# Roots of all batches in front of the second half of the first row transfers, and one gather moved behind a rotation

### Which function is being tuned?

```python
def _L0_ffn_ref(x, router_w, w_gate, w_up, w_down):
    logits = xt @ router_w.T
    topk_vals, topk_idx = jax.lax.top_k(logits, TOP_K)
    g = jax.nn.sigmoid(topk_vals)
    g = g / (g.sum(axis=-1, keepdims=True) + 1e-10)
    for e in range(E):
        ge = jnp.sum(jnp.where(topk_idx == e, g, jnp.zeros_like(g)), axis=-1)
        h = jax.nn.silu(xt @ w_gate[e]) * (xt @ w_up[e])
        out = out + ge[:, None] * (h @ w_down[e])
...
x = x + 0.5 * _L0_ffn_ref(_layernorm(x, axis=-1), ...)
x = x + _L0_attn_ref(_layernorm(x, axis=-1), ...)          # rope on q and k, softmax
x = x + 0.5 * _L0_ffn_ref(_layernorm(x, axis=-1), ...)
x = x + 0.5 * _L1_ffn_ref(_layernorm(x, axis=-1), ...)
x = x + _L1_attn_ref(_layernorm(x, axis=-1), ...)
x = x + 0.5 * _L1_ffn_ref(_layernorm(x, axis=-1), ...)
```

### Which lines change?

In the first stage the row transfers of a group are issued in two halves. Behind the first half of group 0 POOL takes the roots of groups 2 and 3. On VectorE the statistics of batches 5, 6 and 7 follow the places of group 0, normalising batches 6 and 7 comes between the choice and the places of group 1, and the split of the experts' weights moves from group 1 to group 2. In the second stage the gather of batch 2 moves on POOL behind the rotation of batch 0, the root of batch 1 and a memset.

```diff
-                    if at := t.after(4):
+                    if (at := t.after(4)) and at.u != 2:
                         norm.gather(pool, at, (0, 1) if at.u == 1 else (0, 1, 2, 3))
...
                             pool.wait_ge(q_filled, low + 1)
+                        norm.gather(pool, t.after(4), (0, 1, 2, 3))
...
-    def scatter(self, pool, g):
+    def scatter(self, pool, g, half):
...
-        for n in range(g * self.M, (g + 1) * self.M):
+        for n in range(g * self.M + half * NT, g * self.M + (half + 1) * NT):
...
                 for g in range(GROUPS):
-                    sorter.scatter(pool, g)
-                    if g + 2 < GROUPS:
-                        sorter.root(pool, g + 2)
+                    for half in range(GROUP):
+                        sorter.scatter(pool, g, half)
+                        if g == 0 and half == 0:
+                            for late in range(2, GROUPS):
+                                sorter.root(pool, late)
...
                 for g in range(GROUPS):
-                    if g + 1 < GROUPS:
-                        sorter.normalise(dve, GROUP * (g + 1))
-                        sorter.normalise(dve, GROUP * (g + 1) + 1)
+                    if g < GROUP:
+                        for k in range(GROUP):
+                            sorter.normalise(dve, GROUP * (g + 1) + k)
                     sorter.choose(dve, g)
-                    if GROUP * (g + 2) < B:
-                        sorter.statistics(dve, GROUP * (g + 2))
+                    if g == 0:
+                        sorter.statistics(dve, 4)
+                    if g == 1:
+                        for k in range(GROUP):
+                            sorter.normalise(dve, 3 * GROUP + k)
                     sorter.positions(dve, g)
-                    if GROUP * (g + 2) < B:
-                        sorter.statistics(dve, GROUP * (g + 2) + 1)
+                    if g == 0:
+                        for u in range(5, B):
+                            sorter.statistics(dve, u)
...
-                    if g == 1:
+                    if g == GROUPS - 2:
                         for k in range(CHUNKS):
```

### Where does the old version spend its time?

The page is one execution under the profiler, slowest core; times in us unless marked ns, Lnnn a source line. Parts: engine busy times, 40 slices in busy tenths (PEclk is TensorE's granted clock), DMA queues, the critical chain, the costliest instruction groups (busy, mean ns, idle before and its releaser), DMA issues. The chain is left out here.

```text
span 1159.0 us, 19009 instructions
## 1 busy us (share of the span) xinstructions
PE 873.0 (75%) x5072; PEld 490.4 (42%) x5072; DVE 794.4 (69%) x2174; ACT 581.5 (50%) x1138; POOL 395.0 (34%) x443
## 2 busy tenths in 40 slices
PE   3117998822588988888989897978899746599867
PEld 3116877611233333333333333326678523256534
DVE  5355664356897979897988788826766568467554
ACT  1103665550266666665666566654445335345456
POOL 2566500077413126161323130305675511111033
PEclk9999999955799999998999899959999969799979
DMA  8512433234442425151424141312233143111133
GB/s 249 117 60 76 136 103 110 89 82 114 115 112 60 116 46 148 43 145 28 115 53 120 38 105 37 143 59 63 81 91 85 47 137 118 58 38 52 36 107 112
DMA packets 128608, 105.54 MB, mean 91 GB/s; under 512 B 23296, under 2 KB 111872, under 8 KB 128256
## 3 DMA queue, kind: packets, MB, share of 16 engines
q1 hardware_dynamic: 120064, 86.94, 27.5%
q0 software_dynamic: 8448, 17.45, 4.7%
HBM read 58.55 MB, written 45.25 MB: 90 GB/s over the span
## 5 line engine op out<-in xcount | busy, mean ns | idle before, releaser
L1305 DVE TENSOR_REDUCE heads_row_max<-heads_ring_ps 128x2 f32<-128x1024 f32 x256 | 311.2, 1221 | 68.0 <-PE heads_ring_ps L1068 66.6
L1227 ACT ACTIVATE heads_prob<-heads_ring_ps 128x1024 f32<-128x1024 f32 x256 | 257.5, 1024 | 155.3 <-PE heads_ring_ps L1049 149.7
L1068 PE MATMUL heads_ring_ps<-heads_kx,heads_qx 64*128 64x512 f32 x512 | 114.1, 445 | 58.1 <-ACT heads_prob L1227 30.5
L1037 PE MATMUL heads_value_ps<-heads_prob,heads_vx 128*32 128x512 f32 x1024 | 147.1, 648 | 5.0 <-ACT heads_prob L1227 4.8
L1049 PE MATMUL heads_ring_ps<-heads_qx,heads_kx 64*128 64x512 f32 x512 | 128.2, 502 | 9.1 <-DVE heads_row_max L1305 9.1
L1049 PEld LDWEIGHTS heads_ring_ps<-heads_qx,heads_kx 64*128 64x128 f32 x512 | 49.7, 194 | 142.9 <-issue 86.0
L2377 POOL DMA_INDIRECT heads_result<-moe_a_sorted_y,moe_a_tables_back x64 | 61.8, 966 | 112.0 <-POOLq L2438 92.6
L1492 POOL DMA_INDIRECT moe_b_sorted_x<-route_xn,route_at_now x64 | 61.9, 968 | 99.5 <-DVE route_at_now L1630 81.7
L1068 PEld LDWEIGHTS heads_ring_ps<-heads_kx,heads_qx 64*128 64x128 f32 x512 | 51.0, 194 | 91.7 <-issue 50.1
L2177 POOL DMA_INDIRECT moe_b_sorted_y<-heads_before,moe_b_expert_place x72 | 69.0, 959 | 35.6 <-issue 23.4
L1869 POOL DMA_INDIRECT moe_a_sorted_x<-sort_xn,moe_a_tables_at x64 | 63.7, 995 | 45.0 <-DVE moe_a_tables_at L1821 26.4
(11 more groups left out here) (349 smaller groups left out, 1873.3 us busy)
## 6 DMA issues: line engine op xcount, KB each, us to landing
heads_qx<-heads_spilled SPq DMA_DIRECT2D x128, 64.0 KB, 2.4
heads_kx<-heads_spilled SPq DMA_DIRECT2D x128, 64.0 KB, 2.4
heads_spilled<-heads_hi SPq DMA_DIRECT2D x48, 128.0 KB
heads_result<-moe_b_sorted_x SPq DMA_DIRECT2D x72, 66.0 KB, 1.9
sort_tile_x<-moe_a_sorted_x SPq DMA_DIRECT2D x72, 64.0 KB, 1.8
moe_a_sorted_y<-sort_tile_y SPq DMA_DIRECT2D x72, 64.0 KB, 1.7
heads_spilled<-heads_lo SPq DMA_DIRECT2D x32, 128.0 KB
ffn_a_result<-moe_b_sorted_y SPq DMA_DIRECT2D x8, 512.0 KB, 4.1
```

The lines of the kernel that those rows point to most:

```text
L1037: last = nc.tensor.matmul(value_ps[32 * j:32 * j + 32, :], vx[at.par][:, c, 4 * g + j, :], prob[2 * (s % 2) + j // 2][:, j % 2, :], start= ...
L1068: last = nc.tensor.matmul(ring_ps[max_turn(at, n) % 3][:, low, :], rows(qx[at.par], head)[:, tile * P:(tile + 1) * P], rows(kx[at.par], he ...
L1227: nc.scalar.activation(prob[n % 4][:], ring_ps[score_turn(now, n) % 3][:], ACT.Exp, scale=float(DH) ** -0.5).then_inc(exp_done, 1)
L1305: nc.vector.tensor_reduce(row_max[:, q, :, slot % 2, tile], ring_ps[max_turn(at, n) % 3][:], AX_X, ALU.max).then_inc(row_max_done, 1)
```

### What were the times without the change?

| | |
|---|---|
| time before, median of 3 | 1162.36 us (1159.82 to 1165.69) |
| profiled execution: its time, its span | 1160.7 us, 1159.0 us |
| busy: PE, DVE, ACT, POOL | 75%, 69%, 50%, 34% |
| mean granted clock of TensorE | 0.919 |
| row transfers of the first stage on POOL (L1869) | x64, 995 ns each, 63.7 us |
| gathers of the second stage on POOL (L2377) | x64, 966 ns each, 61.8 us |
| weight split on VectorE (L2000), x4 | 4.63 us, from 63.77 us |

### What was predicted before the run?

The prediction took the first stage's expert tiles to wait for routing, and routing for small POOL operations behind row transfers. 1162.4 - 30 (first stage) - 3.5 (second stage) = 1129 us, range 1119 to 1140.

### Did it help?

Run time went down by 2.9%.

The changed kernel takes 1127.96 us, the median of 4 runs (1119.44 to 1133.27); the kernel before took 1161.09 us beside it (4 runs, 1157.92 to 1165.69). The ratio is 0.9705 with a 95% interval of 0.9635 to 0.9775: faster by about 33 us. The profiled execution's span went from 1159.0 to 1125.3 us.

The account below looks back on a forecast made before the run.

Parts of the forecast that it names:

- The terms of the 30 us: First stage: shorter VectorE waits for roots and logits start the tile loop near 71 us, nearly all 30 us reaching the end.
- 10 us off VectorE's first wait for roots: First stage: late roots behind eight transfers instead of sixteen, ready at about 39 us instead of 48.95.
- 13.1 us for the second wait: First stage: last roots ready by 41 us, while VectorE still chooses experts, so the whole wait goes.
- 2.7 us for two statistics moved into the rest of the first wait: First stage, VectorE: the last two statistics, 2.7 us together, fill what stays of the first wait.
- 4.2 us for the last logits under the weight split: First stage, VectorE: the 4.63 us weight split covers the 4.18 us wait for the last logits.
- The strongest way to end slower: DMA crowding stretches 72 tiles by 0.5 us each, 36 us in all, about 1165 us; slower had chance 0.02.
- the term of 3.5 us: Second stage: first batch gains about 7 us, but gathers delay the second rotation; cosine product moves from 300.67 to about 297.

### Why was the prediction right, and where a step was off?

**The cause.** The kernel became 33 us faster because the first stage's tile loop starts 29.56 us earlier, at 71.00 us instead of 100.56. The prediction said 30 us and near 71 us. Two runs separate this from the transfers that also end earlier: with the transfers left early and the loop held back to 95.73 us, the kernel took 1155.31 us; with the loop left early and the last group's transfers held back by 10 us, it took 1130.26 us, like the changed kernel (1127.96; the kernel before took 1161.09). The gather of the second stage is not the cause either: with the first stage's change alone the kernel took 1131.33 us.

**The terms of the 30 us.** The prediction added 10 us off VectorE's first wait for roots, 13.1 us for the second wait, 2.7 us for two statistics moved into the rest of the first wait, and 4.2 us for the last logits under the weight split. All four hold in size. With only POOL's order changed, so that the late roots stand behind eight and sixteen transfers, the loop started at 77.23 us, 23.3 us earlier; what was then still missing was 2.6 us of waiting for roots and 4.14 us of waiting for logits.

**An engine that was only 34% busy set the pace.** POOL's small roots, 2 us each, stood behind transfers that hold POOL for 1.26 us apiece. The Trainium skill, in "Perfetto Trace Analysis", section "DMA Instruction — SWDGE (GPSIMD)", says that the profiled interval of such a transfer ends when POOL's processors have written the descriptors, not when the data has moved. The trace agrees: after the last transfer's interval, POOL's next instruction waited a further 1.43 us for the data to land. So the 1.26 us are POOL's own time, 0.96 us busy and 0.30 us between two transfers, and the first late root stood 20.2 us behind the start of sixteen transfers before the change and 10.1 us behind eight after it; reordering POOL's program is what shortens that.

**No crowding.** The strongest way to end slower was that transfers and the tiles' own loads and stores would stretch the tiles by 0.5 us each. They overlap for 41 us now instead of 29, and the loop took 131.28 us instead of 130.87. Over the eight traces of the kernels with and without the change it took 130.7 to 135.1 us, and the longest is that of a kernel whose first stage is the old one.

**The step that was off: the second stage, 3.5 us.** The prediction let the first batch gain 7 us from its rotation and give half of it back, because the same gathers then stand in front of the second batch's rotation. The gain came (the first row maximum 7.7 us earlier from the stage's start), but more was given back: the cosine product of the second batch, which was to come 3.7 us earlier, came 1.8 us earlier. The first exponential starts 75.6 to 76.6 us after the stage's start with this one gather moved (four traces) and 77.1 to 79.5 us with it in place (three traces), about 2 us apart on average. At the store of the last batch but one even that is gone: it comes 516.3 to 517.7 us after the start with the gather moved and 516.6 to 518.4 with it in place, 0.5 us apart on average. So the term of 3.5 us measured 2 us at the exponentials and 0.5 us at that store, where traces of one kind differ by up to 1.8 us among themselves. The prediction saw VectorE wait for the rotation itself. In the trace the late rotation goes through ScalarE: ScalarE casts the rotated q of the second batch, sits 16.13 us waiting for it, and only then negates the first batch's maxima, for which TensorE's next product waits; VectorE's new wait of 5.92 us is for that product. That the gathers in front of the second rotation are behind it was shown by moving the next gather as well: the second rotation then came 9 us earlier, the exponentials 6.4 us earlier and the store of the last batch but one 9 us earlier, all counted from the stage's start (one trace; the single time of that kernel, 1123.57 us, lies within the spread of the changed one).

**Why the total fits nevertheless.** In part this is luck. The two profiled spans differ by 33.7 us. The lead was 29.15 us at the start of the second stage and 31.0 when its exponentials began; at the last but one store of that stage's results it was 28.35 (what ate 2.6 us in between was not followed), and at the last store 34.33. These last 6 us stand in a stretch that the change does not touch, and in which TensorE's clock came back sooner; the last section shows it. So in this pair of traces 6 us of the clock stand where the 3.5 us of the second stage were forecast. The first stage's 30 us are shown; the 3 us by which the medians differ beyond that are within what the runs scatter.

### What carries over to other kernels?

An engine that is idle two thirds of the time can still set the pace through the order of its program: look at what a short operation stands behind, and put it in front of as many long ones as its own inputs allow. Add up the waits that end at that engine, and move other work into what is left of them. When work is moved out of one consumer's way, follow it to the place where it now stands: the eight gathers that were moved cost the second batch nearly all that the first had gained, and a gain of some 9 us came only where the next eight moved too.

### What did the runs show of the hardware that was not expected?

**The same work at two clocks.** In the last batch of the second stage each of eight traces (the kernel before, the changed one, and six variants of the two) shows TensorE's granted clock falling from full speed to 0.50 (1.2 of 2.4 GHz) after a short pause, in which TensorE waited 1.45 us for ScalarE's copy in front of the router's logits. The two executions below differ in when it came back. Windows of the changed kernel with its last row transfers held back, then of the changed kernel itself, counted alike from the store of the batch before (length, busy time of PE, PEld, DVE, ACT and POOL, granted clock, share of DMA time, GB/s):

```profile
731.05:741.05 10.00, 8.61 (x36) 1.91 (x28) 7.59 (x42) 4.46 (x5) 0.80 (x1) 0.50 0.00 0
741.05:751.05 10.00, 7.92 (x34) 1.61 (x32) 0.00 (x0) 5.81 (x6) 0.00 (x0) 0.50 0.23 54
```

```profile
731.64:741.64 10.00, 7.64 (x44) 1.81 (x36) 7.15 (x40) 6.09 (x7) 0.29 (x1) 0.69 0.00 0
741.64:751.64 10.00, 7.04 (x54) 2.46 (x51) 1.11 (x7) 6.77 (x11) 0.00 (x0) 1.00 0.24 54
```

From that store to the next, the batch took 80.0 to 80.5 us in six of the eight traces, that of the kernel before among them, and 74.2 and 73.2 us in two, the changed kernel and the one with the first stage's change alone. The program is the same there in all of them; what brings the clock back sooner in two is not shown. So two profiles can differ by 6 us in a batch that no edit touches, and a single trace's span should be read stage by stage.

**Memory fill and normalising at once.** While POOL filled a buffer for 7.10 us, VectorE's normalisation beside it took 7.28 us, before and after; the same four operations took 1.27 us for the batch ahead. In the changed kernel:

```profile
219.71 1.27 DVE L98 TENSOR_SCALAR heads_xn<-heads_x,heads_mv,heads_rstd 128x128 f32<-128x128 f32 x4 [1.45 <-POOL heads_rstd L89]
...
237.38 7.28 DVE L98 TENSOR_SCALAR heads_xn<-heads_x,heads_mv,heads_rstd 128x128 f32<-128x128 f32 x4 [1.43 <-POOL heads_rstd L89]
237.40 7.10 POOL L998 MEMSET heads_qx<- 32x4096 f32 x2
```

The Trainium skill, in "SBUF — State Buffer", section "Who interferes with whom", says that VectorE and GpSimd share a pair of ports, and that where VectorE runs in a mode that takes both ports, whichever of the two issues first holds the pair for its whole instruction and blocks the other. These rows fit that; they do not show VectorE's mode, and no run here moved the fill away.

**Row transfers and the weight split at once.** While VectorE splits the weights (4.63 us, two inputs in SBUF), two row transfers take up to 1.97 us on POOL instead of 0.96. In the changed kernel the split runs from 59.56 us, and POOL shows:

```profile
60.17 1.44 POOL L1870 DMA_INDIRECT moe_a_sorted_x<-sort_xn,moe_a_tables_at  x1 [0.30 <-issue]
61.92 1.97 POOL L1870 DMA_INDIRECT moe_a_sorted_x<-sort_xn,moe_a_tables_at  x1 [0.30 <-issue]
```

The slow pair follows the split wherever it stands: before the change the split began at 63.77 us and the transfers at 63.95 and 66.13 took 1.88 and 1.97 us; with only POOL's order changed it began at 53.38, and those at 53.63 and 55.74 took 1.81 and 1.97. That the split slows them is shown by this; by what means, is not.
